# Slot indices ahead of softmax weights, 39 expert tiles instead of 40, and the final stage in six groups, in a routed AdaLN block

**Trace summary.** One profiled execution on the slowest core, in us unless ns is written; L12 is line 12 of the kernel. 1 busy time (PEld: TensorE's weight loads), 2 busy tenths in 40 slices (PEclk: granted clock), 3 DMA queues, 4 the chain that ended last, 5 costly groups with the idle time before them and its releaser, 6 DMA issues.

```text
span 548.7 us, 19968 instructions
## 1 busy us (share of the span) xinstructions
PE 421.1 (77%) x8192; PEld 331.8 (60%) x8192; DVE 409.7 (75%) x641; ACT 306.1 (56%) x459; POOL 236.2 (43%) x234
## 2 busy tenths in 40 slices
PE   2656799999999999999969778860313999898840
PEld 2323577877788777777758667750313766666530
DVE  5797699898989899999967859989683444444417
ACT  3545777888777888888756523331301444444313
POOL 2130334533354344533433166660005677777730
PEclk9888799999999999999988979996655999999985
DMA  8001411111111111222211100000201111111225
GB/s 274 11 6 43 135 40 33 38 42 35 37 37 38 42 42 37 73 75 74 72 33 41 42 0 1 0 2 1 76 1 33 41 51 49 51 49 50 50 96 158
DMA packets 22455, 27.55 MB, mean 50 GB/s; under 512 B 6754, under 2 KB 15330, under 8 KB 22244
## 3 DMA queue, kind: packets, MB, share of 16 engines
q1 hardware_dynamic: 19812, 21.09, 13.4%
q0 software_dynamic: 2560, 5.25, 3.2%
HBM read 13.21 MB, written 4.72 MB: 33 GB/s over the span
## 4 chain that ended last, share of the span: by engine, by line
PE 41%; DVE 24%; issue 10%; ACT 8%; POOL 7%; DMA 5%; SPq 2%; POOLq 0%; DVEq 0%; ACTq 0%
PE ps L1206 7%; PE ps L1191 5%; PE ps L1207 5%; ACT arena L664 5%; PE ps L1208 5%; DVE arena L865 4%; POOL scratch_y L568 4%; PE ps L1096 3%; DMA C<-scratch_h,arena 3%; PE ps L1098 3%; PE ps L1240 3%; PE ps L1097 3%; SPq L438 2%; DVE arena L915 2%; DVE xs L928 1%
## 5 line engine op out<-in xcount | busy, mean ns | idle before, releaser
L515 POOL TENSOR_SCALAR_AFFINE_SELECT arena<-arena 128x256 f32<-128x256 f32 (+1 forms) x112 | 104.8, 954 | 170.5 <-ACT arena L664 170.3
L865 DVE TENSOR_TENSOR arena<-arena 128x1024 f16<-128x1024 f32 x128 | 160.4, 1273 | 16.7 <-POOL arena L515 10.1
L664 ACT ACTIVATE arena<-ps,sqb 128x1024 f32<-128x1024 f32 x128 | 135.4, 1113 | 20.5 <-PE ps L1227 18.2
L1206 PEld LDWEIGHTS ps<-arena 128*128 128x128 bf16 x896 | 82.5, 98 | 30.0 <-issue 24.5
L1206 PE MATMUL ps<-arena 128*128 128x65 f16 x896 | 96.2, 195 | 1.5 <-DVE arena L865 1.0
L1207 PE MATMUL ps<-arena 128*128 128x64 f16 x896 | 95.4, 196 | 0.0
L1208 PE MATMUL ps<-arena 128*128 128x65 f16 x896 | 94.7, 193 | 0.0
L719 ACT ACTIVATE arena<-ps,b1s 128x128 f32<-128x128 f32 x160 | 45.7, 368 | 80.6 <-PE ps L1098 80.5
L1208 PEld LDWEIGHTS ps<-arena 128*128 128x128 f16 x896 | 84.1, 100 | 0.0
L1207 PEld LDWEIGHTS ps<-arena 128*128 128x128 bf16 x896 | 84.1, 98 | 0.0
L557 POOL DMA_INDIRECT C<-scratch_h,arena x40 | 41.4, 1035 | 59.5 <-DVE arena L1041 47.6
(11 more groups left out here) (237 smaller groups left out, 1327.5 us busy)
## 6 DMA issues: line engine op xcount, KB each, us to landing
arena<-w_dram SPq DMA_DIRECT2D x8, 512.0 KB, 3.5
arena<-w2h SPq DMA_DIRECT2D x64, 32.0 KB, 2.3
arena<-w2l SPq DMA_DIRECT2D x64, 32.0 KB, 2.0
C<-scratch_y SPq DMA_DIRECT2D x4, 512.0 KB, 5.4
xs<-x_dram SPq DMA_DIRECT2D x4, 256.0 KB, 4.0
arena<-wvT_dram SPq DMA_DIRECT2D x1, 1024.0 KB, 8.4
arena<-w1h SPq DMA_DIRECT2D x32, 32.0 KB, 2.0
arena<-w1l SPq DMA_DIRECT2D x32, 32.0 KB, 2.0
```

Source lines behind the costliest of these rows:

```text
L515: return nc.gpsimd.affine_select(out=ap, in_=ap, compare_op=ALU.is_ge, fill=0.0, base=0, pattern=[[0, ap.shape[1]], [1, P]], channel_multi ...
L664: nc.scalar.activation(A32[g % A_BUFS], Sb[i % S_BUFS], ACT.Square, bias=sqb[:, 0:1], scale=SQ_SCALE).then_inc(sq_done, 1)
L865: nc.vector.tensor_tensor(Alo[g % A_BUFS], a, hi, ALU.subtract).then_inc(lo_done, 1)
L1206: mm(y, hi[rows, off:off + P], vv[:, 0:HD + 1], start=first and m == 0, stop=True, skip_group_check=True)
```

**Starting point.**

| what | us |
|---|---|
| PE / DVE / ACT / POOL busy | 421.1 / 409.7 / 306.1 / 236.2 |
| last tokens' columns copied (L975) until router choice mask (L998) ends | 387.91 to 394.73 |
| one-hots (L1027 to L1031) | 402.48 to 410.16 |
| scatter indices (L1041) ready | 413.19 |
| first gather issued (L557), its rows landed | 414.16, 416.89 |
| first scatter, last scatter issued (L568) | 426.89, 528.38 |
| first load of pairs (L477) | 530.71 to 534.37 |
| ScalarE on the first four tiles (L726) | 534.46 to 535.74 |
| VectorE on all 16 tiles (L1081 to L1088) | 535.85 to 545.93 |
| end of the span | 548.7 |

**Reference program.**

```python
h = _layernorm(x, axis=-1) * (1 + cb) + sb
xf = h.reshape(B * S, D)                       # 2048 x 128
scores = xf @ Wr + br                          # 8 experts
_, top_idx = jax.lax.top_k(scores, 2)
mask = jax.nn.one_hot(top_idx, E).sum(-2) > 0
router_weights = softmax(where(mask, scores, -inf))
hid = gelu(einsum('td,edp->etp', xf, W1) + b1[:, None, :])   # p = 512
y = einsum('etp,epd->etd', hid, W2) + b2[:, None, :]
x = x + gb * einsum('te,etd->td', router_weights, y)
```

**Change tried.** It has five parts. (1) On VectorE, splitting the last two chunks of expert weights (L871) and the softmax weights move from ahead of the ranks to behind the slot indices; `w_ready` is now signalled once. (2) One-hots of slots are made for both choices in two instructions, one-hots of rows in four halves; the table's products put the tokens of both choices into the same columns, so that no sum is left to VectorE, and their last wait is for half of a choice. (3) The token indices are written straight from the table with a signal of their own for the gathers; the scatters wait for a second signal. (4) NS is 39 instead of 40. (5) Loads of pairs, final arithmetic and stores go in six groups of 2, 3, 3, 3, 3 and 2 tiles instead of four of 4.

```diff
--- before.py
+++ after.py
@@ -70,10 +70,11 @@
 CHUNK = 1024
 SPLIT_AT = (9, 10, 11, 12, 14, 15)
 
-NS = 2 * B * N // P + E
+NS = (2 * B * N + E * (P - 1)) // P
 RING = 8
 OWNERS = 8
 AHEAD = 6
+GROUPS_OUT = ((0, 2), (2, 5), (5, 8), (8, 11), (11, 14), (14, 16))
 NTAB = 2 * P + E + 16 + P + NS + TILES + NS
 
 
@@ -234,8 +235,7 @@
         tile_i = view(29280, [2, TILES], I32)
         row_f = view(29408, [2, TILES], F32)
         tile_f = view(29536, [2, TILES], F32)
-        at_slot = view(29664, [2, 2, NS], F32)
-        tok_f = view(30304, [NS], F32)
+        at_slot = view(29664, [3, NS], F32)
         used_f = view(30464, [NS], F32)
         to_f = view(30624, [NS], F32)
         past = view(30784, [NS, E], F32)
@@ -377,7 +377,7 @@
         row_free = sem("expert_row_buffer_free")
         b2_cleared = sem("b2_rows_cleared")
         b2_split = sem("b2_rows_as_f16")
-        ld_pair = [sem(f"pairs_loaded{i}") for i in range(CH)]
+        ld_pair = [sem(f"pairs_loaded{i}") for i in range(len(GROUPS_OUT))]
         base_done = sem("residual_and_b2")
         weighted_done = sem("second_choice_weighted")
         half_done = sem("first_choice_weighted")
@@ -472,15 +472,14 @@
                 sp.dma_start(sH[CT * P * c:CT * P * (c + 1)].rearrange("(t p) d -> p t d", p=P),
                              rows16[:, CT * c:CT * (c + 1)].rearrange("p t a d -> p t (a d)")).then_inc(rows_stored, 16)
             for i in range(RING):
-                sp.wait_ge(put_sem[i], 16 * (NS // RING))
-            for c in range(CH):
-                sp.dma_start(pairs[:, CT * c:CT * (c + 1)].rearrange("p t a d -> p t (a d)"),
-                             sY[2 * CT * P * c:2 * CT * P * (c + 1)].rearrange("(t p a) d -> p t (a d)", p=P, a=2))\
-                  .then_inc(ld_pair[c], 16)
-            for c in range(CH):
-                sp.wait_ge(fin_done, c + 1)
-                sp.dma_start(out[CT * c:CT * (c + 1)].rearrange("t p d -> p t d"), acc[:, CT * c:CT * (c + 1), :]).then_inc(out_done, 16)
-            sp.wait_ge(out_done, 16 * CH)
+                sp.wait_ge(put_sem[i], 16 * len(range(i, NS, RING)))
+            for i, (t0, t1) in enumerate(GROUPS_OUT):
+                sp.dma_start(pairs[:, t0:t1].rearrange("p t a d -> p t (a d)"),
+                             sY[2 * P * t0:2 * P * t1].rearrange("(t p a) d -> p t (a d)", p=P, a=2)).then_inc(ld_pair[i], 16)
+            for i, (t0, t1) in enumerate(GROUPS_OUT):
+                sp.wait_ge(fin_done, i + 1)
+                sp.dma_start(out[t0:t1].rearrange("t p d -> p t d"), acc[:, t0:t1, :]).then_inc(out_done, 16)
+            sp.wait_ge(out_done, 16 * len(GROUPS_OUT))
 
         @block.gpsimd
         def _(gp):
@@ -560,6 +559,8 @@
 
             def scatter(s):
 
+                if s == 0:
+                    gp.wait_ge(idx_done, 2)
                 gp.wait_ge(y_done, s + 3)
                 if s >= RING // 2:
                     r = s - RING // 2
@@ -720,9 +721,9 @@
                                                 bias=b1s[:, bass.ds(e, 1), pt])
                 last.then_inc(g_ok, 1)
             act.wait_ge(w_ready, 1)
-            for c in range(CH):
-                act.wait_ge(ld_pair[c], 16)
-                for t in range(CT * c, CT * (c + 1)):
+            for i, (t0, t1) in enumerate(GROUPS_OUT):
+                act.wait_ge(ld_pair[i], 16)
+                for t in range(t0, t1):
                     last = nc.scalar.activation(acc[:, t, :], pairs[:, t, 0, :], ACT.Copy, scale=w12[:, 0, t:t + 1])
                 last.then_inc(half_done, 1)
 
@@ -974,8 +975,6 @@
                 v.wait_ge(tr_done, CH + c + 1)
                 nc.vector.tensor_copy(hT[:, c], ps[:, 2 + c, :].bitcast(F16)).then_inc(hT_dve, 1)
 
-            for j in (6, 7):
-                chunk_lo(j)
             v.wait_ge(sc_ps, CH)
             every = lambda ap: ap[:, :, None].to_broadcast([P, TILES, E])
             orders = order[:, None, :].to_broadcast([P, TILES, E])
@@ -996,12 +995,6 @@
             pick(sco, second, top[:, 1])
             link(nc.vector.tensor_tensor(cand, best, second, ALU.add))
             nc.vector.tensor_copy(mask16, cand).then_inc(mask_done, 1)
-            v.wait_ge(exp_done, 1)
-            link(nc.vector.tensor_tensor(rk, rk, cand, ALU.mult))
-            link(nc.vector.tensor_reduce(out=mx[:], in_=rk, axis=AX.X, op=ALU.add))
-            link(nc.vector.reciprocal(mx[:], mx[:]))
-            nc.vector.tensor_tensor(wts, rk, every(mx[:]), ALU.mult).then_inc(w_ready, 1)
-
             both = lambda ap: ap[:, None, :, :].to_broadcast([P, 2, TILES, E])
             v.wait_ge(rank_ps, 1)
             totals = ps[:, 0, P:P + E]
@@ -1023,23 +1016,32 @@
             link(nc.vector.tensor_scalar(tile_i, where_i, 7, None, ALU.arith_shift_right))
             nc.vector.tensor_copy(row_f, row_i)
             link(nc.vector.tensor_copy(tile_f, tile_i))
+            slots = lambda ap: ap.to_broadcast([P, 2, TILES, NS])
+            link(nc.vector.tensor_tensor(hot_tile[:, :, :, 1, :], slots(tile_f[:, :, :, None]),
+                                         slots(tab[:, None, None, T_SLOT:T_SLOT + NS]), ALU.is_equal))
+            nc.vector.tensor_tensor(hot_tile[:, :, :, 0, :], hot_tile[:, :, :, 1, :],
+                                    slots(tab[:, None, T_TOK:T_TOK + TILES, None]), ALU.mult)
             for a in range(2):
-                nc.vector.tensor_tensor(hot_tile[:, a, :, 1, :], tile_f[:, a, :, None].to_broadcast([P, TILES, NS]),
-                                        tab[:, None, T_SLOT:T_SLOT + NS].to_broadcast([P, TILES, NS]), ALU.is_equal)
-                link(nc.vector.tensor_tensor(hot_row[:, a], row_f[:, a, :, None].to_broadcast([P, TILES, P]),
-                                             tab[:, None, T_COL:T_COL + P].to_broadcast([P, TILES, P]), ALU.is_equal))
-                nc.vector.tensor_tensor(hot_tile[:, a, :, 0, :], hot_tile[:, a, :, 1, :],
-                                        tab[:, T_TOK:T_TOK + TILES, None].to_broadcast([P, TILES, NS]), ALU.mult).then_inc(hot_done, 1)
+                for half in range(2):
+                    t = slice(TILES // 2 * half, TILES // 2 * (half + 1))
+                    nc.vector.tensor_tensor(hot_row[:, a, t], row_f[:, a, t, None].to_broadcast([P, TILES // 2, P]),
+                                            tab[:, None, T_COL:T_COL + P].to_broadcast([P, TILES // 2, P]), ALU.is_equal).then_inc(hot_done, 1)
             v.wait_ge(table_ps, 1)
-            link(nc.vector.tensor_copy(at_slot.rearrange("p a b s -> p (a b s)"), ps[:, 7, 0:4 * NS]))
-            nc.vector.tensor_tensor(tok_f, at_slot[:, 0, 0], at_slot[:, 1, 0], ALU.add)
-            link(nc.vector.tensor_tensor(used_f, at_slot[:, 0, 1], at_slot[:, 1, 1], ALU.add))
-            nc.vector.tensor_copy(tok_i, tok_f)
+            nc.vector.tensor_copy(tok_i, ps[:, 7, 0:NS]).then_inc(idx_done, 1)
+            link(nc.vector.tensor_copy(at_slot.rearrange("p a s -> p (a s)"), ps[:, 7, 0:3 * NS]))
+            link(nc.vector.tensor_tensor(used_f, at_slot[:, 1], at_slot[:, 2], ALU.add))
             link(nc.vector.tensor_scalar(used_f, used_f, -1.0, 1.0, ALU.mult, ALU.add))
-            link(nc.vector.scalar_tensor_tensor(out=to_f, in0=tok_f, scalar=2.0, in1=at_slot[:, 1, 1], op0=ALU.mult, op1=ALU.add))
+            link(nc.vector.scalar_tensor_tensor(out=to_f, in0=at_slot[:, 0], scalar=2.0, in1=at_slot[:, 2], op0=ALU.mult, op1=ALU.add))
             link(nc.vector.tensor_tensor(used_f, used_f, tab[:, T_DUMP:T_DUMP + NS], ALU.mult))
             nc.vector.tensor_tensor(to_i, used_f, to_f, ALU.add).then_inc(idx_done, 1)
 
+            for j in (6, 7):
+                chunk_lo(j)
+            v.wait_ge(exp_done, 1)
+            link(nc.vector.tensor_tensor(rk, rk, cand, ALU.mult))
+            link(nc.vector.tensor_reduce(out=mx[:], in_=rk, axis=AX.X, op=ALU.add))
+            link(nc.vector.reciprocal(mx[:], mx[:]))
+            link(nc.vector.tensor_tensor(wts, rk, every(mx[:]), ALU.mult))
             link(nc.vector.tensor_tensor(picks, chosen, both(wts), ALU.mult))
             nc.vector.tensor_reduce(out=w12, in_=picks, axis=AX.X, op=ALU.add).then_inc(w_ready, 1)
 
@@ -1074,18 +1076,18 @@
                     gelu_low(s + 1, s + 1)
                 expert_rows(s, s)
 
-            v.wait_ge(w_ready, 2)
-            for c in range(CH):
-                v.wait_ge(half_done, c + 1)
-                for t in range(CT * c, CT * (c + 1)):
+            v.wait_ge(w_ready, 1)
+            for i, (t0, t1) in enumerate(GROUPS_OUT):
+                v.wait_ge(half_done, i + 1)
+                for t in range(t0, t1):
                     last = nc.vector.scalar_tensor_tensor(out=acc[:, t, :], in0=pairs[:, t, 1, :], scalar=w12[:, 1, t:t + 1],
                                                           in1=acc[:, t, :], op0=ALU.mult, op1=ALU.add)
                 last.then_inc(weighted_done, 1)
-                v.wait_ge(weighted_done, c + 1)
```

(23 more changed lines are left out.)

**After the run.** New time over old: 0.9858, so faster.

The kernel after takes 541.15 us (median of 4 runs, 540.15 to 541.27) against 549.14 us before: a ratio of 0.9858, 95% interval 0.9834 to 0.9881, or 8.0 us less by the medians. The forecast was 541.0 us. The sum was right; its terms were not all right.

A forecast was written before the change was run, and what follows sets the result against it. It took VectorE's chain from scores to slot table, GpSimd's issues in the expert slots, then VectorE at the end as bounds; 4.9 + 2.6 + 0.6 = 8.1 us gave 541.0 us, within 538.5 to 543.8.

The forecast's parts named there:

- VectorE's chain, 1.6 + 2.4 us: VectorE from router scores to slot table: moving the weight split saves 1.6 us, moving the softmax ahead of the ranks 2.4.
- The moved work fits into TensorE's register loads: Between slot table and TensorE's first transpose: some 4.5 us of moved VectorE work fits into 8.02 us of register loads.
- The forecast's rival: Moved VectorE work ends last before the first expert tile, gathers and it slow each other, six groups stall: about 550.5 us; slower 0.02.
- Half as many products behind the last one-hots, 0.6 us: Slot table's products on TensorE: only 8 of 16, which take 1.25 us, now follow the last one-hots, saving 0.6 us.
- One register load less, 0.3 us: TensorE before its first transpose: 23 register loads instead of 24 save 0.3 us.
- the forecast's 4.9 us for the earlier start: Start of the GpSimd-bound expert stage: table ready 4.6 us earlier plus 0.3 us of register loads moves the first scatter 4.9.
- One slot, 2.6 us: GpSimd's issues in the expert slots: one slot fewer saves a gather and a scatter, 1.32 us each, 2.6 us.
- The final stage, 0.6 us: Final stage on VectorE: start 1.2 us earlier, four more wide instructions cost 0.7, smaller last store gives 0.1; together 0.6 us.

**Why the prediction was right.**

The forecast was 541.0 us and the kernel takes 541.15. The cause is two of the five parts: VectorE comes to the router's scores and to the ranks 4.0 us sooner in all, since work that nobody was waiting for no longer stands ahead of them, and one expert tile (slot) fewer saves a gather and a scatter, 2.6 us of GpSimd's time. With the new order on VectorE alone the kernel took 544.73 us against 548.66 (ratio 0.9942, 0.9920 to 0.9965), and with 39 slots alone 546.20 us (0.9952, 0.9927 to 0.9977). The other two experiments on single parts changed nothing that can be measured: new tables and early indices alone 0.9999 (0.9978 to 1.0020), six groups alone 0.9997 (0.9972 to 1.0022). The four alone add up to 1.1%, the whole change to 1.4% (1.2 to 1.7); each interval is some 0.23% to either side, so the rest is within what the runs can tell. With all parts but the six groups the kernel took 542.05 us against 548.53.

**VectorE's chain, 1.6 + 2.4 us: right.** The forecast said that VectorE split weights while the router's products were done, and waited for an exponential while the ranks were. The scores now start 1.60 us and the ranks another 2.41 us earlier, counted from the same events in both traces. With this order alone the stretch up to the first expert tile shrank by 3.99 us.

**The moved work fits into TensorE's register loads: right.** With the order alone, TensorE's idle time before its first transpose stayed at 8.00 us (8.02 before). That these loads end last was shown by taking 23 of them out of that place in the kernel after: the idle time fell from 8.8 to 5.7 us, and then ended with VectorE's signal. So VectorE's moved work had 2.9 us to spare. (That kernel as a whole took 546.30 us, since each load then stood in the loop over the tiles.) The forecast's rival, that gathers and moved work slow each other, came true for one gather, whose issue took 1.97 us instead of 1.00; it too lay inside the register loads and cost nothing.

**Half as many products behind the last one-hots, 0.6 us: wrong.** One-hots are VectorE's matrices that TensorE multiplies into the slot table. The forecast counted from the end of the products to the first transpose. TensorE's register loads do not wait for that end. With the new tables alone the last products took 0.72 us instead of 1.25, and the idle time behind them grew from 8.02 to 8.61 us. What counts is when TensorE's program passes its last wait for one-hots. There only 0.2 us was won, by VectorE, whose one-hots took 7.49 us instead of 7.68.

**One register load less, 0.3 us: wrong.** In the three kernels with 39 slots and all loads ahead of the loop it took 9.57 to 9.65 us from the last one-hots to the first transpose, in the four with 40 slots 9.31 to 9.38. The trace's records of the load instructions show where: the last block's load, for 7 registers, took 1.07 to 1.09 us, a load for 8 in the same stretch took 0.59 or 0.60. Why is open.

Together these two cut the forecast's 4.9 us for the earlier start to 3.94 us up to the first transpose, as the traces of before and after have it. Up to the first scatter it is 4.2 us, as this one followed the first transpose by 7.4 us before and by 7.1 us after. In the eight traces that takes 6.9 to 7.7 us, and mostly the more, the later TensorE's granted clock comes back: it is 0.50 (1.2 GHz) while TensorE stands idle for the table and the register loads, and returns to 1.00 (2.4 GHz) 3.5 us behind the first transpose in the kernel after, 5.7 us in the kernel before, and 6.0 to 6.1 us in the three kernels in which it takes 7.6 us or more.

**One slot, 2.6 us: right.** The forecast priced a slot at one gather and one scatter, 1.32 us each. In both kernels most scatters start 2.65 us apart, and with 39 slots alone the kernel took 2.6 us less. The stretch from the first transpose to the last scatter is shorter by more in the traces: 108.9 to 110.3 us in the four with 40 slots, 105.1 to 106.4 in the three with 39 that keep the register loads ahead of the loop. The rest is not the slot's. Some of GpSimd's issues in this stretch, 7 to 13 in each of these seven kernels, take 1.1 to 1.5 us instead of 1.02, always those that begin while VectorE is in the middle of a subtraction (see the last section). What they take above 1.02 us adds up to 2.9 us in the kernel before, 2.0 in the kernel after and 3.6 to 4.9 in the others. Without it the time from the first to the last scatter is 97.8 to 98.6 us with 40 slots and 95.1 to 95.9 with 39, and the means are 2.6 us apart.

**The final stage, 0.6 us: not settled.** VectorE started 1.7 us earlier (1.2 forecast) and paid some 0.9 us for more instructions (0.7 forecast); the smaller last store gave 0.5 us (0.1 forecast). The forecast left out that the third group may come late. In the kernel after VectorE was idle for 1.17 us for it, and the stretch from the last scatter to the end took 20.2 us, against 20.3 before. With six groups alone that idle time was 0.23 us and the stretch took 19.3 us. The term lies between 0.1 and 1.0 us by traces, and the timed runs don't resolve it.

The forecast of 8.1 us thus met 8.0 with two terms that were too high: by 1.0 us at the start of the expert stage, and by 0.5 us at the end as the trace of the kernel after has it. In the two traces the stretch from the first transpose to the last scatter made up for it, with 3.85 us instead of 2.6: 0.9 us because the issues of the kernel after were held up less, and 0.3 us ahead of its first scatter. Neither was in the forecast, and both vary from trace to trace by as much where nothing in the stage was changed. That the sum came within 0.2 us of the measured time is therefore partly luck.

**What to carry to other kernels.**

Look for the wait that is already over when a serial engine gets to it: work that stands in front of it and isn't needed soon can go behind it, into a stretch in which another engine sets the time. When a gap is charged to an engine's sequencer, count from the last wait that its program passed and not from the end of its last product, since register loads run while products drain. And before moving such loads into a loop, compare the two engines' time per turn: here they stood at 2.4 and 2.65 us, and half a microsecond more on TensorE, the faster of the two, made that stage 9 us longer.

**What the runs showed of the hardware.**

Reading expert numbers into TensorE's registers is dear: in the kernel before the loads of slots 16 to 39 fill the 9.3 us between the last one-hots and the first transpose, about 0.37 us per register (2.93 us from one block of eight to the next). The load instruction itself is the small part, 0.59 us for eight registers in the trace's records; behind it stand, for each register, a register operation and a check of the value's bounds, 0.28 us together. Whether the kernel could do without the check was not tried. In the loop over the tiles, one load at a time stopped TensorE for 0.5 us per tile. A block of 7 registers was slower than one of 8 by 0.5 us in its load instruction, in all three kernels that had it.

A VectorE subtraction with both inputs in SBUF held up GpSimd's issues of gathers and scatters that began during it. An example from the timeline of the kernel before, VectorE and GpSimd:

```profile
430.65 0.68 DVE L1056 TENSOR_TENSOR arena<-arena 128x512 f16<-128x512 f32 x1
...
430.86 1.38 POOL L557 DMA_INDIRECT C<-scratch_h,arena  x1 [0.30 <-DVE C L1062]
432.54 1.02 POOL L568 DMA_INDIRECT scratch_y<-C,arena  x1 [0.31 <-issue]
```

The first issue began with 0.48 us of the subtraction left and took 0.36 us more than 1.02. The eight traces hold 624 issues beside each kernel's first, which took 1.23 to 1.26 us. Of them 95 took 1.08 to 1.97 us, and each of the 95 began while such a subtraction ran, with 0.19 us or more of it left; what they took above 1.02 us was what was left of the subtraction less 0.11 to 0.17 us. The other 529 took 1.05 us at most, among them 23 that began with less than 0.2 us of such an instruction left or within 0.04 us of its start, and 194 in which one began only later. In the kernel after, the second gather is issued at 408.23, behind the start (408.11) of the second of two subtractions that split weights until 409.32, and takes 1.97 us; the first one, issued at 406.68 ahead of both, took no longer than first gathers do. The Trainium skill says under "SBUF — State Buffer", section "Who interferes with whom", that a VectorE instruction with two SBUF inputs contends with a GpSimd instruction that reads SBUF; the trace agrees. The early gather cost nothing, since the register loads end later, but in the slots, where GpSimd sets the pace, the issues that were held up added 2.0 us in the kernel after and 2.9 us in the kernel before.
